# Moments of the last four x tiles on ScalarE, their Newton step on GpSimd, and new engine orders

**Profiler page.** How to read it: one execution, slowest core, us unless ns; L and a number is a source line. 1 busy time by engine, 2 the same in 40 slices (tenths; PEclk the granted TensorE clock), 3 DMA queues, 4 the chain that set the end, 5 groups by cost and what they waited for, 6 DMA issues and landing times. The chain is left out here.

```text
span 223.8 us, 4080 instructions; the slowest of 8 cores (221.0 to 223.8 us)
## 1 busy us (share of the span) xinstructions
PE 184.4 (82%) x1330; PEld 146.9 (66%) x1330; DVE 179.9 (80%) x465; ACT 141.1 (63%) x280; POOL 123.7 (55%) x156
## 2 busy tenths in 40 slices
PE   0014698999998889889988789979998979999994
PEld 0013377999997877455754345434697969999893
DVE  4399959888987699896589678996589998999951
ACT  4548997686665148968457788986654364764520
POOL 1669678647589410775226435658452584776530
PEclk9999999999999999999999999997999999999999
DMA  5950000000000000000000000000000000000111
GB/s 155 241 179 0 3 0 0 3 1 0 3 0 0 1 4 0 0 3 0 0 0 3 0 3 1 0 4 0 3 0 1 0 3 0 23 3 23 50 50 47
DMA packets 4037, 4.52 MB, mean 20 GB/s; under 512 B 304, under 2 KB 3760, under 8 KB 4016
## 3 DMA queue, kind: packets, MB, share of 16 engines
q1 hardware_dynamic: 4016, 4.26, 6.5%
HBM read 3.21 MB, written 1.05 MB: 19 GB/s over the span
## 5 line engine op out<-in xcount | busy, mean ns | idle before, releaser
L729 PE MATMUL duo<-gu_hi,xT_hi 128*128 128x352 f32 x128 | 43.0, 337 | 1.1 <-DVE hb L929 1.1
L660 ACT ACTIVATE prob<-duo 128x768 f32<-128x768 f32 (+1 forms) x48 | 40.3, 884 | 5.2 <-PE duo L795 4.8
L730 PE MATMUL duo<-gu_lo,xT_hi 128*128 128x352 f32 x128 | 41.4, 325 | 0.0
L502 POOL TENSOR_TENSOR hb<-hb,h_rs 128x704 f32<-128x704 f32 x16 | 22.2, 1390 | 28.9 <-DVE h_rs L947 28.8
L523 POOL TENSOR_SCALAR_AFFINE_SELECT prob<-prob 128x512 f32<-128x512 f32 x32 | 20.5, 651 | 29.5 <-ACT prob L660 29.2
L732 PE MATMUL duo<-gu_hi,xT_lo 128*128 128x352 f32 x128 | 31.2, 325 | 0.0
L630 ACT ACTIVATE mags<-hb 128x352 f32<-128x352 f32 x32 | 15.0, 469 | 20.5 <-DVE hb L956 14.2
L729 PEld LDWEIGHTS duo<-gu_hi,xT_hi 128*128 128x128 f32 x128 | 24.5, 191 | 2.3 <-issue 1.9
L765 PE MATMUL near<-dn_hi,hT_hi 128*128 128x256 f32 x80 | 23.3, 291 | 2.4 <-DVE xT_lo L923 1.0
L730 PEld LDWEIGHTS duo<-gu_lo,xT_hi 128*128 128x128 f32 x128 | 24.4, 191 | 0.0
L809 PE MATMUL near<-prob,vext 128*32 128x512 f32 (+3 forms) x256 | 22.2, 449 | 1.6 <-POOL prob L523 0.9
(11 more groups left out here) (127 smaller groups left out, 455.8 us busy)
## 6 DMA issues: line engine op xcount, KB each, us to landing
out<-x SPq DMA_DIRECT2D x8, 128.0 KB, 1.7
w_src<-in_L_ffn_w_down SPq DMA_DIRECT2D x2, 352.0 KB, 8.9
x<-in_L_attn_x SPq DMA_DIRECT2D x2, 256.0 KB, 5.7
x<-in_L_attn_x SPq DMA_DIRECT2D x1, 512.0 KB, 9.3
w_src<-in_L_ffn_w_gate SPq DMA_DIRECT2D x1, 384.0 KB, 3.2
w_src<-in_L_ffn_w_up SPq DMA_DIRECT2D x1, 384.0 KB, 7.6
w_src<-in_L_ffn_w_gate SPq DMA_DIRECT2D x1, 256.0 KB, 6.5
w_src<-in_L_ffn_w_up SPq DMA_DIRECT2D x1, 256.0 KB, 6.9
```

Source lines behind the costliest of these rows:

```text
L502: pool.tensor_tensor(h, h, per_block(h_rs[:, i % 2, :], HB), ALU.mult).then_inc(q["h_norm"], 1)
L660: act.activation(prob[k][:, 2 * hp:2 * hp + 2, :], duo[hp][:, :, 0:width], ACT.Exp, scale=float(HD) ** -0.5).then_inc(at["probs"], 1)
L729: pe.matmul(o, hi[:, k, :], gu_hi[:, k, col:col + HALF], start=(k == 0), stop=False)
L730: pe.matmul(o, hi[:, k, :], gu_lo[:, k, col:col + HALF], start=False, stop=False)
```

**Starting point.**

| what | us |
| --- | --- |
| median of 3 runs | 224.93 (223.85 to 225.72) |
| the profiled execution, its own time | 225.57 |
| its span, slowest core (of 221.0 to 223.8) | 223.8 |
| TensorE busy | 184.4 (82%) |
| VectorE busy | 179.9 (80%) |
| ScalarE busy | 141.1 (63%) |
| GpSimd busy | 123.7 (55%) |

**Computes.**

```python
def fp4_quant_dequant(x):                    # blocks of 16 along the last dim
    xb = x.reshape(shape[:-1] + (shape[-1] // 16, 16))
    scale = jnp.maximum(jnp.max(jnp.abs(xb), axis=-1, keepdims=True) / 6.0, jnp.float32(1e-12))
    xn = xb / scale
    idx = jnp.searchsorted(_MID, jnp.abs(xn))
    return (_GRID[idx] * jnp.sign(xn) * scale).reshape(shape)

def fp4_linear(x, w):
    return jnp.einsum('bsk,nk->bsn', fp4_quant_dequant(x), fp4_quant_dequant(w))

def ffn(x, w_gate, w_up, w_down):            # 256 -> 704 -> 256
    h = jax.nn.silu(fp4_linear(x, w_gate)) * fp4_linear(x, w_up)
    return fp4_linear(h, w_down)

x = x + 0.5 * ffn(_layernorm(x), w_gate, w_up, w_down)    # x: 16 x 512 x 256 float32
x = x + attn(_layernorm(x))                  # causal, 16 heads of 16, q = k = v = x
x = x + 0.5 * ffn(_layernorm(x), w_gate, w_up, w_down)
```

**Modification.** Group 4 (tiles 12 to 15) joins the groups whose moments ScalarE takes and those whose Newton step and factors GpSimd makes. `ln_stats:4` and `rstd:4` leave VectorE's table. ScalarE's `moments` can now wait for the attention's last addition to x. All four tables are laid anew, the steps being otherwise the same ones. The lines of the diff around the second feed-forward's first tiles, and the code:

```diff
 TENSOR_ORDER
-    score:46 turn_x:8 turn_o:6 score:47 pv:28 pv:29 pv:30 pv:31 gate_up_left:8 turn_o:7 turn_x:9 gate_up_right:8
+    score:46 turn_x:8 turn_o:6 score:47 pv:28 pv:29 pv:30 pv:31 turn_o:7 turn_x:9 gate_up_left:8 gate_up_right:8
     turn_x:10 gate_up_left:9 turn_x:11 gate_up_right:9 gate_up_left:10 gate_up_right:10 gate_up_left:11
...
 VECTOR_ORDER
-    x_rc:5 o_copy:6 x_lo:8 rsum:6 x_grid_y:5 o_copy:7 context:6 x_ns:5 x_grid_code:5 rsum:7 context:7 mul_left:8
-    x_lo:9 ln_stats:4 mul_right:8 x_lo:10 h_top:8 x_top:6 h_den:8 mul_left:9 h_rs:8 rstd:4 mul_right:9
...
+    o_copy:6 x_lo:8 rsum:6 context:6 o_copy:7 rsum:7 context:7 x_grid_y:5 x_lo:9 mul_left:8 x_grid_code:5
+    x_lo:10 mul_right:8 h_top:8 mul_left:9 h_den:8 h_rs:8 x_top:6 x_top:7 mul_right:9 x_den:6 x_rc:6 h_grid_y:16
...
 SCALAR_ORDER
-    gate_left:8 x_hi:9 x_hi:10 gate_right:8 center:12 center:13 gate_left:9 center:14 x_hi:11 gate_right:9
...
+    exps:46 exps:47 x_mags:5 x_hi:9 gate_left:8 moments:4 x_hi:10 gate_right:8 center:12 gate_left:9 center:13
+    center:14 center:15 gate_right:9 x_hi:11 h_mags:16 gate_left:10 h_mags:17 gate_right:10 x_mags:6
...
 GPSIMD_ORDER
-    add:6 x_quant:5 add:7 power:4 h_norm:8 x_norm:6 h_quant:8 x_quant:6 x_norm:7 h_norm:9 x_quant:7 h_norm:10
...
+    add:6 add:7 x_quant:5 power:4 h_norm:8 x_norm:6 h_quant:8 x_quant:6 x_norm:7 h_norm:9 x_quant:7 h_norm:10
...
-    ACT_MOMENTS = (0, 1, 2)
-    POOL_NEWTON = (0, 2)
+    ACT_MOMENTS = (0, 1, 2, 4)
+    POOL_NEWTON = (0, 2, 4)
...
-                act.wait_ge(x_loaded[g], 16)
+                if first < NT:
+                    act.wait_ge(x_loaded[g], 16)
+                else:
+                    act.wait_ge(at["x_added"], NG * ((first - NT) // TPS + 1))
...
-                    act.activation(spare[:, t, :], x[:, first + t, :], ACT.Copy, scale=1.0 / D,
+                    act.activation(spare[:, t, :], x[:, first % NT + t, :], ACT.Copy, scale=1.0 / D,
...
-                    op = act.activation(spare[:, t, :], x[:, first + t, :], ACT.Square, bias=shift[:, t:t + 1],
+                    op = act.activation(spare[:, t, :], x[:, first % NT + t, :], ACT.Square, bias=shift[:, t:t + 1],
```

More of the change, by code:

```diff
@@ L34 @@
 TENSOR_ORDER = """
[L35 to L38, removed]
+    w_turn:0 w_sub:0 w_turn:1 w_turn:2 w_turn:3 w_sub:1 w_sub:2 w_turn:4 w_sub:3 turn_x:0 w_turn:5 w_turn:6
@@ L39 @@
+    w_sub:4 w_sub:5 w_turn:7 turn_x:1 w_sub:6 w_sub:7 gate_up_left:0 gate_up_right:0 gate_up_left:1 turn_x:2
+    w_turn:8 gate_up_right:1 w_sub:8 turn_x:3 w_turn:9 gate_up_left:2 w_turn:10 w_sub:9 gate_up_right:2 w_sub:10
+    w_turn:11 turn_x:4 gate_up_left:3 turn_x:5 w_sub:11 gate_up_right:3 turn_h:0 gate_up_left:4 h_sub:0
     gate_up_right:4 turn_h:1 down:0 h_sub:1 gate_up_left:5 turn_h:2 gate_up_right:5 h_sub:2 down:1 turn_h:3
-    down:2 h_sub:3 turn_x:6 down:3 gate_up_left:6 turn_x:7 gate_up_right:6 turn_h:4 h_sub:4 gate_up_left:7
@@ L41 @@
-    turn_q:0 gate_up_right:7 turn_q:1 score:0 down:4 score:1 turn_q:2 score:2 score:3 score:4 pv:0 score:5
+    down:2 h_sub:3 turn_x:6 down:3 gate_up_left:6 turn_x:7 turn_h:4 gate_up_right:6 h_sub:4 gate_up_left:7
+    turn_q:0 gate_up_right:7 turn_q:1 score:0 down:4 score:1 score:2 turn_q:2 score:3 score:4 pv:0 score:5
     turn_h:5 score:6 pv:1 pv:2 pv:3 turn_q:3 down:5 score:7 turn_o:0 score:8 turn_q:4 score:9 score:10 pv:4
-    score:11 turn_h:6 score:12 pv:5 pv:6 pv:7 turn_h:7 down:6 turn_q:5 down:7 score:13 score:14 turn_q:6
@@ L44 @@
-    score:15 pv:8 turn_o:1 turn_q:7 score:16 score:17 score:18 pv:9 score:19 score:20 pv:10 pv:11 score:21
-    turn_q:8 score:22 pv:12 score:23 turn_q:9 pv:13 score:24 pv:14 pv:15 score:25 turn_o:2 turn_q:10 score:26
-    score:27 pv:16 turn_o:3 turn_q:11 score:28 score:29 pv:17 score:30 turn_q:12 score:31 pv:18 pv:19 score:32
+    score:11 turn_h:6 pv:5 score:12 pv:6 pv:7 turn_h:7 down:6 turn_q:5 down:7 score:13 turn_q:6 score:14
+    score:15 pv:8 turn_o:1 turn_q:7 score:16 score:17 score:18 score:19 pv:9 pv:10 score:20 score:21 pv:11
@@ L47 @@
+    turn_q:8 score:22 score:23 pv:12 turn_q:9 pv:13 score:24 pv:14 pv:15 score:25 turn_o:2 turn_q:10 score:26
+    score:27 pv:16 turn_o:3 turn_q:11 score:28 score:29 pv:17 score:30 turn_q:12 score:31 score:32 pv:18 pv:19
     score:33 turn_q:13 score:34 pv:20 score:35 turn_o:4 turn_q:14 score:36 score:37 pv:21 pv:22 score:38 pv:23
-    score:39 turn_q:15 score:40 score:41 pv:24 turn_o:5 score:42 score:43 pv:25 score:44 pv:26 pv:27 score:45
-    score:46 turn_x:8 turn_o:6 score:47 pv:28 pv:29 pv:30 pv:31 gate_up_left:8 turn_o:7 turn_x:9 gate_up_right:8
+    score:39 turn_q:15 turn_o:5 score:40 score:41 pv:24 score:42 score:43 pv:25 score:44 pv:26 pv:27 score:45
@@ L50 @@
+    score:46 turn_x:8 turn_o:6 score:47 pv:28 pv:29 pv:30 pv:31 turn_o:7 turn_x:9 gate_up_left:8 gate_up_right:8
     turn_x:10 gate_up_left:9 turn_x:11 gate_up_right:9 gate_up_left:10 gate_up_right:10 gate_up_left:11
-    gate_up_right:11 turn_h:8 turn_x:12 h_sub:8 turn_x:13 gate_up_left:12 down:8 gate_up_right:12
-    gate_up_left:13 turn_h:9 turn_x:14 gate_up_right:13 h_sub:9 gate_up_left:14 turn_x:15 turn_h:10
-    gate_up_right:14 h_sub:10 down:9 turn_h:11 gate_up_right:15 gate_up_left:15 h_sub:11 down:10 turn_h:12
@@ L54 @@
-    down:11 turn_h:13 down:12 turn_h:14 down:13 turn_h:15 down:14 down:15
+    gate_up_right:11 turn_h:8 turn_x:12 h_sub:8 turn_x:13 gate_up_left:12 down:8 gate_up_right:12 turn_x:14
+    gate_up_left:13 turn_h:9 turn_x:15 gate_up_right:13 h_sub:9 gate_up_left:14 turn_h:10 gate_up_right:14
+    down:9 h_sub:10 gate_up_right:15 turn_h:11 gate_up_left:15 h_sub:11 down:10 turn_h:12 down:11 turn_h:13
+    down:12 turn_h:14 down:13 turn_h:15 down:14 down:15
 """
 VECTOR_ORDER = """
-    w_top:0 w_den:0 w_rs:0 w_top:1 w_den:1 w_grid_y:0 w_grid_y:1 w_grid_code:0 w_grid_code:1 w_rs:1 w_top:2
@@ L88 @@
-    h_grid_y:31 add_y:12 h_grid_code:31 h_lo:14 add_y:13 h_lo:15 add_y:14 add_y:15
+    w_top:0 w_den:0 w_rs:0 w_top:1 w_den:1 w_grid_y:0 x_top:0 w_rs:1 w_grid_y:1 w_grid_code:0 w_grid_code:1
+    w_top:2 w_den:2 w_rs:2 w_top:3 w_grid_y:2 x_den:0 w_grid_code:2 x_rc:0 w_grid_y:3 w_grid_code:3 w_grid_y:4
+    w_grid_code:4 w_den:3 w_rs:3 x_ns:0 w_top:4 x_grid_y:0 w_grid_y:5 w_den:4 x_grid_code:0 w_grid_code:5
+    w_grid_y:6 w_grid_y:7 w_rs:4 w_grid_code:6 w_grid_code:7 x_top:1 rstd:1 w_top:5 x_den:1 x_rc:1 x_lo:0
@@ new lines @@
+    w_den:5 w_grid_y:8 w_grid_code:8 x_grid_y:1 w_rs:5 x_grid_code:1 x_lo:1 w_grid_y:9 x_top:2 w_grid_code:9
+    x_ns:1 x_den:2 mul_left:0 x_ns:2 w_grid_y:10 x_rc:2 w_grid_code:10 w_grid_y:11 mul_right:0 w_grid_code:11
+    x_lo:2 h_top:0 mul_left:1 x_grid_y:2 x_grid_code:2 mul_right:1 h_den:0 h_rs:0 h_top:1 x_lo:3 mul_left:2
+    x_top:3 h_den:1 h_rs:1 h_grid_y:0 h_grid_code:0 mul_right:2 h_grid_y:1 x_lo:4 h_grid_code:1 h_top:2 x_den:3
+    h_grid_y:2 h_grid_code:2 mul_left:3 h_den:2 h_rs:2 mul_right:3 x_rc:3 h_grid_y:3 h_grid_code:3 h_grid_y:4
@@ new lines @@
+    h_top:3 x_lo:5 h_grid_code:4 h_den:3 h_rs:3 h_grid_y:5 h_grid_code:5 mul_left:4 h_grid_y:6 mul_right:4
+    h_grid_code:6 h_top:4 h_den:4 h_grid_y:7 add_y:0 h_grid_code:7 x_grid_y:3 h_rs:4 x_grid_code:3 mul_right:5
+    add_y:1 mul_left:5 h_grid_y:8 x_ns:3 add_y:2 h_top:5 x_lo:6 h_den:5 h_grid_code:8 h_rs:5 h_grid_y:9
+    h_grid_code:9 add_y:3 attn_stats:0 x_lo:7 mul_left:6 attn_rstd:0 ln_apply:0 mul_right:6 h_grid_y:10
+    h_grid_code:10 q_parts:0 mul_left:7 h_top:6 mul_right:7 q_parts:1 h_den:6 h_rs:6 h_grid_y:11 h_top:7
@@ new lines @@
+    h_grid_code:11 add_y:4 q_parts:2 h_grid_y:12 h_den:7 h_grid_code:12 h_rs:7 h_grid_y:13 h_lo:5 h_grid_code:13
+    o_copy:0 h_grid_y:14 q_parts:3 h_grid_code:14 h_grid_y:15 rsum:0 add_y:5 h_grid_code:15 context:0 q_parts:4
+    h_lo:6 o_copy:1 h_lo:7 add_y:6 q_parts:5 add_y:7 attn_stats:1 q_parts:6 attn_rstd:1 q_parts:7 ln_apply:1
+    rsum:1 o_copy:2 q_parts:8 q_parts:9 context:1 rsum:2 o_copy:3 context:2 q_parts:10 rsum:3 context:3
+    q_parts:11 ln_stats:3 q_parts:12 o_copy:4 x_top:4 q_parts:13 rstd:3 q_parts:14 rsum:4 x_den:4 context:4
@@ new lines @@
+    o_copy:5 x_ns:4 x_top:5 x_rc:4 x_den:5 rsum:5 q_parts:15 context:5 x_grid_y:4 x_ns:5 x_rc:5 x_grid_code:4
+    o_copy:6 x_lo:8 rsum:6 context:6 o_copy:7 rsum:7 context:7 x_grid_y:5 x_lo:9 mul_left:8 x_grid_code:5
+    x_lo:10 mul_right:8 h_top:8 mul_left:9 h_den:8 h_rs:8 x_top:6 x_top:7 mul_right:9 x_den:6 x_rc:6 h_grid_y:16
+    h_grid_code:16 x_lo:11 mul_left:10 h_grid_y:17 h_grid_code:17 mul_right:10 h_top:9 x_grid_y:6 x_ns:6
+    x_grid_code:6 x_den:7 mul_left:11 x_rc:7 h_top:10 h_den:9 h_rs:9 h_den:10 x_lo:12 x_ns:7 x_grid_y:7
@@ new lines @@
+    mul_right:11 x_grid_code:7 x_lo:13 h_rs:10 h_grid_y:18 h_grid_code:18 h_grid_y:19 h_grid_code:19 add_y:8
+    mul_left:12 h_grid_y:20 h_top:11 h_grid_code:20 h_den:11 h_rs:11 x_lo:14 mul_right:12 h_grid_y:21
+    h_grid_code:21 h_top:12 mul_left:13 h_grid_y:22 x_lo:15 h_grid_code:22 h_den:12 h_rs:12 mul_right:13
```

(49 more changed lines are left out.)

**Forecast.** In the second feed-forward TensorE and VectorE were taken as nearly full; 2.2 us lost less 1.5 regained adds 0.7 to 224.93, giving 225.6 us, range 222.0 to 228.8.

**After the run.** New time over old: 1.0203, so slower.

| | before | after |
| --- | --- | --- |
| median, us | 225.22 (223.85 to 225.72) | 229.62 (228.86 to 229.81) |
| profiled execution, its own time | 225.57 | 228.86 |
| its span, slowest core (range of the cores) | 223.8 (221.0 to 223.8) | 227.0 (224.1 to 227.0) |
| TensorE, VectorE busy on that core | 184.4, 179.9 | 188.0, 177.1 |
| ScalarE, GpSimd busy on that core | 141.1, 123.7 | 145.3, 125.5 |

The kernel became slower by a ratio of 1.0203 (95% interval 1.0163 to 1.0244), 4.4 us by the medians. The forecast of 225.6 us, with a range up to 228.8, missed it. The work moved as intended: VectorE lost 2.8 us of busy time and ScalarE gained 4.2.

A forecast was written before the change was run, and what follows sets the result against it.

The forecast's parts named there:

- The second feed-forward: Where the change acts: 2.2 us lost to a TensorE stall less 1.5 regained, a net loss of 0.7 us.
- ScalarE's moments: Second feed-forward: four tiles' moments take ScalarE 4.0 us, about 164.6 to 168.6, delaying its copy of tile 10's high part.
- the turn of tile 11: TensorE, second feed-forward: moves from 167.36 to about 169.5 us, waiting for a bank; a stall of about 2.2 us.
- a freed VectorE: Second feed-forward: VectorE loses 4.3 us of work, which removes about 1.5 us of TensorE's idle time.
- GpSimd's Newton step and factors: Second feed-forward: GpSimd's Newton step ends near 172 us, where VectorE's ended before, and costs nothing.
- The other orders: Weights' stage and attention: steps shift by a place or two, put at zero, within about 2 us either way.
- The range: Whole kernel: 222.0 to 228.8 us around the predicted 225.6.

**Why the prediction was wrong.**

The main cause of the measured 4.4 us is in the new orders of the attention, and more than half of it works through TensorE's clock. In the changed kernel a core spent 7.4 us at half clock on average, against 1.4 before. With only one copy of ScalarE and one short stretch of TensorE's matmul steps put back, and the moved moments and all else as changed, the time at half clock was 1.3 us per core and the kernel took 226.40 instead of 229.62 us (1.0033 instead of 1.0203 of the time before, each timed beside it).

- **The second feed-forward.** The prediction said: ScalarE's moments stand ahead of its copy of tile 10 and stall TensorE by 2.2 us at the turn of tile 11, a freed VectorE gives 1.5 us back, and 0.7 us are lost. The net came out: counted from the attention's last output copy to the last addition, the part grew from 60.7 to 61.4 us. The cause of the stall did not, so the size was luck. ScalarE took 3.9 us for the moments and the turn of tile 11 came 2.0 us later, but the turn of tile 10, which does not depend on the moments, was already 2.0 us late. TensorE had lost 0.81 us waiting for the last output copy, a wait which half a tile's gate and up matmuls used to fill, and 1.00 us waiting for tile 10 itself, because VectorE's last step of quantizing it had moved behind a multiplication that waits for a gate. Between the two turns TensorE was busy throughout, and the moments can have cost at most 0.1 us there. From the turn of tile 11 to the end 1.4 us were regained, near the 1.5 predicted; whether by the freed VectorE or by the other new orders no run tells. GpSimd's Newton step and factors took 3.4 us (171.15 to 174.51 us) and ended 11.4 us behind the last output copy, where VectorE's had ended before, as predicted. With the last part's orders and the moments alone changed, the kernel took 1.5 us more than before, of which about 0.7 us come from where the old and the new order were joined.

- **The other orders.** The prediction said: steps shifted by a place or two in the weights' stage and in the attention cost nothing, within 2 us either way. This step failed, and it is the one that made the prediction wrong. The attention's new order alone, with old start and old second feed-forward, took 1.0182 of the time before (some 0.7 us of it from where the orders were joined), and the start's alone 1.0027. The prediction looked up in the trace only the step that the change names, and not the shifts. Two places in the attention mattered.

- **The first: a copy moved out of an idle gap.** ScalarE copies the first sequence's values in 1.05 us. Before, the copy filled its wait for a gate. After, it stood between the second q copy and the first exponential, which waits for nothing else on ScalarE but its table load of 1.28 us (a q copy takes a turned piece of x out of PSUM for the scores). The exponential came 0.95 us later behind that q copy, and TensorE, whose next score matmul waits for that exponential, stood idle for 1.01 us on the slowest core, against 0.26 before. Moved alone in the kernel before, this step made it 1.0121 slower (1.0082 to 1.0160), and the time at half clock rose from 1.4 to 5.8 us per core. Its direct cost is 0.7 us: from the second q copy to the first head group's output copy a core took 10.5 us before, and 11.2 with the copy late and the clock full. On the five cores of the changed kernel whose clock fell there it took 12.0 to 13.2. The length of the copy fits what the Trainium skill states ("ScalarE: Activation LUTs", What ACT_TABLE_LOAD costs): an activation with immediate scale and bias takes 186 ns and 0.833 ns per element, which makes an estimated 1.04 us for 1024 elements. The trace has 1.05, and its table load of 1.28 us is that page's as well. The page adds a drain of about 1.38 us for each load; here the exponential starts 1.29 us after its load does, so none shows.

- **The second: matmul steps exchanged.** In the third head group an output matmul (pv 9) used to fill the time until a score matmul (score 19) could start; two more such neighbours behind them are exchanged with them. With score 19 first, TensorE idled for 0.56 us, was busy for 1.05 instead of 1.61 us of two, and its clock fell to 0.56 in the next two. Alone in the kernel before, this exchange gave a ratio of 1.0010 (0.9981 to 1.0039), no difference, though the time at half clock rose from 1.4 to 2.6 us. With the copy alone put back in the changed kernel, 228.06 us and 4.1 us at half clock were left, and with the exchange put back too, 226.40 us and 1.3 us. So the exchange seems to cost more where the rest of the new orders is in place than alone; it was not put back by itself in the changed kernel. In the profiles the clock fell in this place on six of eight cores of the changed kernel, on four with the exchange alone, on none before and on none with both put back; the same counts at the late copy are five, five with the copy alone, none and none.

- **What the clock costs.** From the second head group's output copy to the fourth's, every core of the kernel before took 23.2 us, and so did the two cores of the changed kernel whose clock stayed full there, the exchange in place. The six that fell took 24.2 to 24.9. So the exchange is free in itself and a fall there costs 1.0 to 1.7 us. From the first head group's output copy to the eighth's, a core that did not fall in between took 61.1 us after and 61.0 to 61.3 before: the rest of the attention's new order costs nothing directly. Over the cores of the changed kernel each microsecond at half clock goes with 0.31 us more span, and in the kernel before with 0.28 (a line through span against time at half clock, all cores and runs). The time is that of the slowest core, whose mean was 227.6 us against 223.6. The lines put a core that never slows at 223.5 against 221.8. By them about 1.7 of these 4.0 us are the orders themselves and about 2.3 the clock; taken part by part, the orders cost 0.6 in the start, 0.7 by the late copy and 0.7 in the second feed-forward, 2.0 in all. The slowest core is mostly the one that fell most: 12.7 us at half clock on average in the changed kernel, 4.2 before.

- **Why the clock falls.** The granted clock goes to half, 1.2 instead of 2.4 GHz, right behind stretches in which TensorE was little busy: 1.05 us of 2 near 121 us on one core, and 2.78 us of 4 between 90 and 94 us on the slowest core, around the late exponential; the slowest core of the kernel before was busy for 3.44 of 4 us between 89 and 93. Low activity does not decide it alone: two cores of the changed kernel had the same waits at score 19 and kept the full clock. What a fall does is plain: the same 16 matmuls took 1.28 us on such a core and 2.07 on one that fell. The Trainium skill has the rule ("TensorE: Matmul & The Clock Gate", What's actually happening): the half clock is the default, and activity releases it. By that rule idling of TensorE that costs nothing in itself can cost afterwards, and the runs agree: the exchange left an unslowed core no slower (221.4 against 221.7 us) and yet raised the time at half clock.

- **The range.** Its upper end of 228.8 us allowed the orders 2 us and the clock none. The profile of before already had the warning: three of eight cores had fallen once, in the attention, and were 223.0 to 223.8 us long where the others had 221.0 to 222.1.

What stays open: why a given core falls in one run and not in another, how the three exchanged neighbours share their effect, and what the moved moments would cost or give with every order otherwise as before. Those were not tried one by one. With the copy and the exchange put back 0.7 us are left, which is no more than the start (0.6) and the second feed-forward (0.7) cost on a core that never slows.

**What to carry to other kernels.**

When a diff lays whole orders anew, look up in the trace what each shifted step of a serial stretch did before: whether it filled an idle gap, and what it now stands ahead of. A 1.05 us copy moved out of its gap and to the head of the attention cost 2.7 us, and a half tile's matmuls taken out of a wait left TensorE idle for 0.8. A size that comes out right is no proof of its cause: look whether the step ahead of the one that you watch is late already. Where TensorE has idle time in an attention, read the granted clock of every core before and after: on eight cores the slowest sets the time, and it is mostly the one that falls most.
